# Two-layer graph network on one core: the second layer's node product from one plain float32 copy instead of three products of rounded parts

**Profile.** How to read it: one execution, slowest core, us unless ns; L and a number is a source line. 1 busy time by engine, 2 the same in 40 slices (tenths; PEclk the granted TensorE clock), 3 DMA queues, 4 the chain that set the end, 5 groups by cost and what they waited for, 6 DMA issues and landing times.

```text
span 1817.8 us, 50510 instructions
## 1 busy us (share of the span) xinstructions
PE 1673.1 (92%) x15335; PEld 1550.4 (85%) x15335; DVE 1596.0 (88%) x6709; ACT 1290.6 (71%) x2791; POOL 1192.1 (66%) x1431
## 2 busy tenths in 40 slices
PE   0089999999999999999969999999999999999995
PEld 0089998998989999899968999999999999998994
DVE  5889999999988888888858999999999999998995
ACT  1056666666666666666647888888888888888885
POOL 6266667776767677677736766766676667666661
PEclk9999999999999999999989999999999999999997
DMA  4056666666666666666647888888888888888884
GB/s 92 16 133 170 171 165 162 165 167 162 166 158 170 168 166 168 162 164 168 170 124 186 230 227 221 226 230 225 223 226 230 224 225 227 233 221 224 225 230 114
DMA packets 217299, 333.24 MB, mean 183 GB/s; under 512 B 31319, under 2 KB 198633, under 8 KB 217280
## 3 DMA queue, kind: packets, MB, share of 16 engines
q1 hardware_dynamic: 180736, 258.15, 52.1%
q0 software_dynamic: 36544, 74.87, 17.4%
HBM read 230.42 MB, written 102.48 MB: 183 GB/s over the span
## 4 chain that ended last, share of the span: by engine, by line
PE 75%; DMA 7%; issue 6%; POOL 5%; DVE 4%; ACT 1%; SPq 1%; POOLq 0%; DVEq 0%
PE ps_z L568 16%; PE ps_u L544 14%; PE ps_z L575 13%; PE ps_x L528 8%; PE ps_g L523 6%; PE ps_e L536 6%; PE ps_e L555 6%; PE ps_e L537 5%; POOL gathered L441 4%; DMA gathered<-h_dram,idx_now 3%; DMA gathered<-in_x_dram,idx_now 3%; PE ps_e L552 2%; DMA all_next_i<-in_dst_dram 1%; DVE packed L851 1%; DVE largest L845 1%
## 5 line engine op out<-in xcount | busy, mean ns | idle before, releaser
L441 POOL DMA_INDIRECT gathered<-in_x_dram,idx_now x556 | 551.7, 992 | 253.8 <-issue 126.3
L441 POOL DMA_INDIRECT gathered<-h_dram,idx_now x556 | 528.8, 951 | 267.3 <-issue 126.9
L568 PE MATMUL ps_z<-wp,act_t 128*120 128x128 f32 x3336 | 457.1, 273 | 0.1
L568 PEld LDWEIGHTS ps_z<-wp,act_t 128*120 128x120 f32 x3336 | 405.5, 184 | 0.4 <-ACT act_t L662 0.4
L575 PE MATMUL ps_z<-msg_part,onehot 128*120 128x128 bf16 x5004 | 371.2, 219 | 0.0
L684 ACT ACTIVATE y_out<-y_sum,shift,rinv 120x128 f32<-120x128 f32 x834 | 363.5, 490 | 0.9 <-DVE shift L990 0.9
L575 PEld LDWEIGHTS ps_z<-msg_part,onehot 128*120 128x120 bf16 x5004 | 352.9, 133 | 0.4 <-issue 0.2
L544 PE MATMUL ps_u<-x_part,wl_part 128*128 128x360 f32 x1668 | 341.1, 340 | 8.3 <-DVE x_part L911 7.6
L544 PEld LDWEIGHTS ps_u<-x_part,wl_part 128*128 128x128 f32 x1668 | 266.3, 188 | 72.4 <-issue 72.3
L911 DVE TENSOR_TENSOR x_part<-ps_x,x_part 128x720 fp32r<-128x720 f32 x278 | 251.0, 903 | 51.4 <-ACT x_part L647 44.6
L660 ACT ACTIVATE msg_part<-ps_e 128x256 bf16<-128x256 f32 x278 | 106.5, 383 | 214.0 <-PE ps_e L555 214.0
(11 more groups left out here) (127 smaller groups left out, 2330.4 us busy)
## 6 DMA issues: line engine op xcount, KB each, us to landing
x_in<-in_x_dram SPq DMA_DIRECT2D x139, 360.0 KB
h_dram<-y_out SPq DMA_DIRECT2D x139, 360.0 KB
x_in<-h_dram SPq DMA_DIRECT2D x139, 360.0 KB, 4.6
res_in<-in_x_dram SPq DMA_DIRECT2D x139, 360.0 KB
out_dram<-y_out SPq DMA_DIRECT2D x139, 360.0 KB
gathered<-in_x_dram,idx_now POOLq DMA_INDIRECT x556
gathered<-h_dram,idx_now POOLq DMA_INDIRECT x556
all_src_i<-in_src_dram SPq DMA_DIRECT2D x1, 488.3 KB
```

Source lines behind the costliest of these rows:

```text
L441: nc.gpsimd.indirect_dma_start(out=gathered[:, slot, k, :], out_offset=None, in_=IN[L.n], in_offset=bass.IndirectOffsetOnAxis(ap=idx_now[: ...
L568: nc.tensor.matmul(ps_z[0:PN, s, t * C:(t + 1) * C], act_t[:, slot, at:at + PN], wp[:, n, :], start=(t == 0), stop=False)
```

**Timings so far.**

| what | value |
|---|---|
| measured time, median of 3 runs | 1819.77 us (1818.88 to 1820.53) |
| the profiled execution | span 1817.8 us |
| PE (TensorE) busy | 1673.1 us, 92% |
| PEld (weight loads) busy | 1550.4 us, 85% |
| DVE (VectorE) busy | 1596.0 us, 88% |
| ACT (ScalarE) busy | 1290.6 us, 71% |
| POOL (GpSimd) busy | 1192.1 us, 66% |
| chain that ended last: share on PE | 75% |
| chain that ended last: DMA, issue, POOL, DVE, ACT | 7%, 6%, 5%, 4%, 1% |

**Computes.**

```python
def _edgeconv(x, src, dst, wa, ba, g, be, rm, rv, wb, bb):
    x_i = x[dst]
    x_j = x[src]
    m = jnp.concatenate([x_i, x_j - x_i], axis=-1)
    m = jax.nn.relu(m @ wa.T + ba)
    m = (m - rm) * (g * jax.lax.rsqrt(rv + BN_EPS)) + be
    m = m @ wb.T + bb
    return jax.ops.segment_sum(m, dst, num_segments=x.shape[0])

h = _edgeconv(x, src, dst, w1a, b1a, g1, be1, rm1, rv1, w1b, b1b)
h = jax.nn.relu(h)
h = h / jnp.maximum(jnp.linalg.norm(h, axis=-1, keepdims=True), NORM_EPS)
h = _edgeconv(h, src, dst, w2a, b2a, g2, be2, rm2, rv2, w2b, b2b)
out = _layernorm(x + h, axis=-1)
```

**Modification.** In the second layer only (`n == 1`), ScalarE evicts the turned nodes to one plain float32 tile, `x_turned`; VectorE's subtraction for the rests is left out; and TensorE makes the node product with one float32 matmul for each half of 360 nodes (two in a step), with the unsplit weights `wl_t`, instead of six float32r matmuls of 360 columns. TensorE no longer waits for the rests there. The first layer is as before.

```diff
@@ buffers
         x_part = sb("x_part", [128, 2, 2, STEP], F32R)
+        x_turned = sb("x_turned", [128, 2, STEP])
@@ tensor, first_products
                     pe.wait_ge(L["xh_made"], i + 1)
-                    pe.wait_ge(L["xl_made"], i + 1)
-                    for w, k in ((0, 0), (0, 1), (1, 0)):
+                    if n == 0:
+                        pe.wait_ge(L["xl_made"], i + 1)
+                        for w, k in ((0, 0), (0, 1), (1, 0)):
+                            for s in range(HALVES):
+                                last = nc.tensor.matmul(ps_u[:, s, 0:SUB], wl_part[:, n, w, :],
+                                                        x_part[:, slot, k, s * SUB:(s + 1) * SUB],
+                                                        start=(w + k == 0), stop=(w == 1))
+                    else:
                         for s in range(HALVES):
-                            last = nc.tensor.matmul(ps_u[:, s, 0:SUB], wl_part[:, n, w, :],
-                                                    x_part[:, slot, k, s * SUB:(s + 1) * SUB],
-                                                    start=(w + k == 0), stop=(w == 1))
+                            last = nc.tensor.matmul(ps_u[:, s, 0:SUB], wl_t[:, n, :],
+                                                    x_turned[:, slot, s * SUB:(s + 1) * SUB], start=True, stop=True)
                     last.then_inc(L["u_ps"], 1)
@@ scalar, turn
                     act.wait_ge(L["xt_ps"], i + 1)
-                    nc.scalar.activation(x_part[:, slot, 0, :].rearrange("p (s c) -> p s c", s=HALVES),
+                    to = x_part[:, slot, 0, :] if n == 0 else x_turned[:, slot, :]
+                    nc.scalar.activation(to.rearrange("p (s c) -> p s c", s=HALVES),
                                          ps_x[:, :, 0:SUB], ACT.Copy).then_inc(L["xh_made"], 1)
@@ vector, step
-                    turn(i + 1, 1 - slot)
                     if n == 0:
+                        turn(i + 1, 1 - slot)
...
-                turn(0, 0)
+                if n == 0:
+                    turn(0, 0)
```

**After the run.** The edit hardly moved the run time (+0.43%).

| | before | after |
|---|---|---|
| time, median | 1819.99 us (1818.88 to 1820.53) | 1828.47 us (1827.44 to 1829.39) |
| ratio after to before | | 1.0043, 95% interval 1.0029 to 1.0057 |
| span of the profiled execution | 1817.8 us | 1826.2 us |
| first to last `v_rows` product (L552 before, L558 after), first layer | 835.8 us | 834.4 us |
| the same, second layer (138 steps) | 836.2 us | 844.1 us |

A forecast was written before the change was run, and what follows sets the result against it. TensorE was taken to bound the second layer: the new product adds 0.25 us a step, the lost wait gives back 0.06, and 0.19 us by 139 steps is 26 us. Forecast 1846 us, range 1833 to 1860, slower at 0.92.

The forecast's parts named there:

- TensorE bounds the second layer: Second layer, 700 us stretch: PE busy 694.40 us, DVE 646.40, ACT 595.67, so work leaving VectorE wins only TensorE's waiting.
- A plain float32 product will be dearer: Second layer's node product on TensorE: 720 float32 columns take 1.23 to 1.36 us, taken as 1.31; step grows by 0.25 us.
- The old product costs 1.06 us: Second layer's node product before the change: six float32r matmuls of 360 columns take 1.06 us from start to start.
- The wait is worth 0.06 us a step, for PE is busy 694.40 of 700 us: TensorE ahead of the second layer's node product: losing the wait for the rests gives back 0.06 us a step on average.
- the step that the forecast read as 0.14 us of waiting: Step shown before: L537 stands 0.62 us ahead of the node product, its twin L536 0.48, so 0.14 us of waiting.
- The range, 1833 to 1860 us: Low end: rate of L568 with all waiting won back; high end: rate of L536, a little beyond, with nothing won back.
- The way to a faster kernel, float32 columns at the rate of the turning, 0.61 us for 720: Node product streams as fast as L528's turning: step loses 0.45 + 0.06 us, about 1749 us; given little, faster overall 0.05.

**Why the forecast of "slower" was right and its size wrong.**

**The main cause.** The change takes a dearer product and gets rid of a wait. The plain float32 product of the 720 nodes costs TensorE more than the six float32r matmuls: under the same wait for the rests the kernel took 1844.25 us with the new product and 1820.82 with the old one (23.4 us), and with no wait in either it took 1828.47 and 1806.53 us (21.9 us). What it got back is the wait itself: taking the rests and the wait away from the old product (its two matmuls for the rests then read the rounded values) made the kernel 14.3 us faster, and putting both back into the new one made it 15.8 us slower. The second layer alone, from its first to its last `v_rows` product, says the same in the profiled executions:

| second layer, us | with the wait | without it | the wait |
|---|---|---|---|
| old product | 836.2 | 821.5 | 14.7 |
| new product | 857.1 | 844.1 | 13.0 |
| the product | 20.9 | 22.6 | |

The change goes from 836.2 to 844.1 us: 22.6 - 14.7, or 20.9 - 13.0, is 7.9 us there, of the 8.5 measured. That both ways give the same is arithmetic. What the runs show is that the product's price is the same within 2 us with the wait and without it, and so is the wait's with either product.

**TensorE bounds the second layer: right.** With VectorE's subtraction kept and only the wait left out, the changed kernel took 1828.3 us, the same as with the subtraction gone, though VectorE was busy for 639.89 us instead of 562.89 in a stretch of 700. The load taken off VectorE was worth nothing. And 0.43 us more work on TensorE in each step (the first edge product made twice) made the second layer 52.6 us longer, 0.38 us a step.

**"A plain float32 product will be dearer": right; the size, 0.25 us a step, was too big.** The forecast had 1.31 us for the new product, between 1.7 ns a column (three matmuls of 128 columns) and 1.9 ns (the edge product of 256 columns). Measured: 1.210 us, or 1.68 ns a column, each of the four instructions 0.302 us. These 0.10 us make 14 of the 17.5 us between 1846 and 1828.5. The 1.9 ns held a cost that is no price of a column: behind the bf16 products the edge product's first instruction takes 0.272 us and every other one of 256 columns 0.216, and when that product was made twice in a row only the first copy paid the 0.056 us. By the Trainium skill, "FP8 and Floating Point Precision", section "TensorE Precision Notes", true float32 takes four passes. The Trainium skill, "TensorE: Matmul & The Clock Gate", section "Back-to-back issue gap", has N/2.4 + 2.5 ns for the isolated gap of one matmul at full clock, and says that at large N it is too high for a stream of them. An estimate from these two, if each of the two instructions makes two passes of 360 columns, is 302.5 ns. The trace agrees with the formula, with 0.302 us, and shows none of that reserve: this was in the middle of a stream.

**"The old product costs 1.06 us": part of that was wait.** Its stretch was 1.068 us. With no wait, the pair of the second edge product and the node product takes 1.424 us, which is the edge product's 0.432 and 0.99 for six matmuls of 0.165 us. So 0.076 us of the stretch were wait. The clean price of the change is thus (0.432 + 1.210 + 0.109) - (1.424 + 0.120) = 0.207 us a step, where 0.109 and 0.120 are the `v_rows` product behind it in the two kernels. The forecast's 0.25 missed it by only 0.04 us, 6 us in all, and that is luck: the new product was taken 0.10 us too dear and the old one 0.07.

**"The wait is worth 0.06 us a step, for PE is busy 694.40 of 700 us": this step failed in its mechanism.** It was worth 0.139 us (1.563 - 1.424), more than twice as much. Only 0.063 of that stood ahead of the node product, where the forecast looked for it; the other 0.076 us stood inside the old product, whose first matmul was late. Two readings were wrong. First, PE's busy time was taken as a bound on what TensorE waits. The kernel without the wait shows that it is none:

```profile
1000.00:1700.00 700.00, 692.43 (x6483) 662.01 (x6482) 582.77 (x2707) 608.19 (x1415) 478.19 (x590) 1.00 0.86 230
```

PE is busy for 692.43 us there, less than before, in a kernel that is 14 us faster; what rose in the same 700 us is the count of matmuls (6359 to 6483) and PEld, from 640.38 to 662.01 us. The Trainium skill, "Trainium Kernel Development and Optimization", section "Performance Expectations", calls matmul busy time a bad metric of the distance to roofline, as matmuls are pipelined, and names the weight loads' busy share as one of two good ones; here the two rows agree with that. Second, the wait was counted from the 0.48 us of the first edge product, so that steps whose second one took the usual 0.47 us passed as steps without a wait. That 0.48 holds the 0.056 us from above; the plain price is 0.432 us. In the step that the forecast read as 0.14 us of waiting, the pair took 1.68 us (1407.92 to 1409.60), 0.26 more than the 1.424 without the wait.

And TensorE waited in all steps. In each of the 116 steps of before between 1000 and 1700 us the node product's first weight load started 0.115 to 0.117 us after the end of VectorE's subtraction, and the pair followed that end one for one: from the subtraction's end to the `v_rows` product it is 1.207 to 1.222 us in each of them, whether the rests were there 0.26 or 0.53 us after the edge product's start. The median step has 0.466 us from the second edge product to the node product, of which 0.03 lie between the load and the first matmul. So the load started some 0.44 us after the edge product's start, where it starts at 0.22 us with the wait gone, and the rests were there at 0.32 us: 0.11 us before the array would have been free (0.432 us). That step lost 0.11 us all the same (its pair of stretches has a median of 1.538 us against 1.424), 0.03 in a late start and 0.08 in the first matmul, which took 0.241 us instead of 0.165. An operand that was in time for the matmul was too late for its weight load. The sign was in the waits of before, for the same 700 us:

```profile
PEld ps_u L544 <- issue: 31.7, 116, 0.5
```

It counts 116 such waits of the weight load, one in every step, and the forecast did not use it. The Trainium skill, "TensorE: Matmul & The Clock Gate", section "Architectural detail: the array is 16× 32×32, not 1× 128×128", says that TensorE's queue can pull weight loads ahead of running matmuls. The traces agree: with the wait gone the load starts 0.22 us after the edge product has begun, 0.21 us before that product's time is over; with the wait it starts at 0.44 us in the median step.

**The sum.** Forecast: 0.25 - 0.06 = 0.19 us a step, 26 us. Measured, by causes: 0.207 - 0.139 - 0.005 (a little less waiting for gathered rows) = 0.063 us, 8.8 us. So the price was 0.04 us too high and the wait 0.08 us too low. But the 0.08 of the wait is the 0.076 us that the forecast had in the old product's 1.06 us instead, and in its sum the two cancel. Taken by stretches, as the forecast added them up, the one ahead of the node product fell by 0.063 us, as good as the forecast's 0.06. The node product's own grew by 1.210 - 1.068 = 0.142 us where 0.25 was forecast. The term that missed is thus the 1.31 us for the new product, 0.10 us a step or 14 us. The remaining 3.5 us are the 1.068 us taken as 1.06 and the small gains of 0.011 us at the `v_rows` product and 0.005 us in the waits for gathered rows. With 1.21 in place of 1.31 the forecast would have been 0.09 us a step, some 1832 us, with the wait's mechanism still wrong.

**The range, 1833 to 1860 us.** Its high end was called the rate of 1.9 ns a column, a little beyond, with nothing won back; that is 1.36 - 1.06 = 0.30 us a step and 1861.5 us, so the end lies short of it. Its low end is about the rate of 1.7 ns a column with 0.06 us won back (0.17 - 0.06, 1835 us). With the 0.139 us that the wait was worth, the same rate would have given about 1824 us.

**The way to a faster kernel, float32 columns at the rate of the turning, 0.61 us for 720: did not come about.** The real product took 1.21 us, twice that.

**Not tried.** Only the third and fourth of the old product's six matmuls read the rests, but the wait stood ahead of all six. Whether the old product keeps the 14 us when the wait stands behind the first two matmuls, with the rests still made and used, is open.

**What to carry to other kernels.**

A wait of TensorE for an operand that comes just in time can cost more than the operand's lateness. Here it also held back the weight load, which otherwise ran under the matmul ahead. Price such a wait by the start-to-start time of the waiting matmuls together with the group ahead of them, not by PE's busy time, and look whether the weight load follows the operand's maker by the same small time in every step. Take a price per column from instructions inside a run of the same kind, not from the first one behind another kind. Price the old and the new product in the same way: a stretch that holds a hidden wait is no price.

**What was not expected of the hardware.**

- Float32 instructions ran at 0.84 to 0.85 ns a column (0.109 us for 128 columns, 0.216 for 256, 0.302 for 360), two of them for a matmul; the first of the edge product's, of 256 columns, behind bf16 products, took 0.056 us more. What this is paid for wasn't tried. The traces hold a hint: there the weight load starts only 0.054 us before its matmul, as in the node product with the wait, where it starts 0.031 us before and the first matmul takes 0.076 us more. Where a load starts 0.21 us ahead, nothing is added. Against it stands the first turning of gathered rows, 0.054 us ahead as well and only 0.007 us longer than the next.
- Three float32r products of rounded parts (2160 columns, 0.99 us) are cheaper than one plain float32 product (720 columns, 1.21 us), by 0.22 us in 720 nodes, if nothing waits for the parts.
- Waits for gathered rows act as a buffer. The two stretches that can hold them take 0.946 us without any; they grew from 1.008 to 1.034 us when the step became 0.11 us shorter, fell from 1.003 to 0.971 us when the wait was put back into the changed kernel, and were down at 0.946 us when the step became 0.4 us longer. So a fifth of the 19 us that losing the wait gave was taken back.
